# One tile's comparison shared between ScalarE and VectorE in a two-layer graph attention kernel

### Which function is being tuned?

```
seq = (x @ W_seq).reshape(N, 16, 32)
scores = leaky_relu(score1[:, :, None] + score2[:, None, :], 0.2)   # 16 x 2048 x 2048
scores = scores + (1.0 - adj) * MASK_VAL
hidden = einsum('hij,jhd->ihd', softmax(scores), seq)
x = layernorm(x + elu(hidden @ W_out + b_out))
```

### What was edited?

Tile 9 of each unit of layer 0 is compared by two engines: ScalarE does columns 0 to 1,535, VectorE columns 1,536 to 2,047. Tile 9 is now in both lists, `vector_tiles` and `scalar_tiles`; the mask of tiles 8 and 9 waits for both. Layer 1 has no shared tile. Later lines move down by one or two.

```diff
-        self.vector_tiles = vector_tiles
+        self.vector_tiles, self.shared_tile = vector_tiles
-        self.scalar_tiles = [t for t in range(T) if t not in vector_tiles]
+        self.scalar_tiles = [t for t in range(T) if t not in self.vector_tiles or t == self.shared_tile]

-L0 = Layer("l0", 16, 4, (5, 13), (0, 1), (8, 4), 10, 12)
-L1 = Layer("l1", 8, 4, (), (), (8, 8), 4, 4)
+L0 = Layer("l0", 16, 4, ((5, 9, 13), 9), (0, 1), (8, 4), 10, 12)
+L1 = Layer("l1", 8, 4, ((), None), (), (8, 8), 4, 4)

 (ScalarE)
-                    nc.scalar.activation(firsts(lay, t).bitcast(u8),
-                                         row(lay, s % 2), ACT.Identity,
+                    part = slice(0, 3 * N // 4) if t == lay.shared_tile else slice(0, lay.W)
+                    nc.scalar.activation(firsts(lay, t).bitcast(u8)[:, part],
+                                         row(lay, s % 2)[:, part], ACT.Identity,

 (VectorE)
-                    nc.vector.tensor_scalar(firsts(lay, t).bitcast(u8), row(lay, s % 2),
+                    part = slice(3 * N // 4 if t == lay.shared_tile else 0, N)
+                    nc.vector.tensor_scalar(firsts(lay, t).bitcast(u8)[:, part], row(lay, s % 2)[:, part],
```

### Where does the old version spend its time?

One profiled execution on the slowest core, in us unless ns is written; L12 is line 12 of the kernel. 1 busy time (PEld: TensorE's weight loads), 2 busy tenths in 40 slices (PEclk: granted clock), 3 DMA queues, 4 the chain that ended last, 5 costly groups with the idle time before them and its releaser, 6 DMA issues.

```text
span 1053.6 us, 31474 instructions
## 1 busy us (share of the span) xinstructions
PE 1010.7 (96%) x13096; PEld 865.3 (82%) x13096; DVE 863.7 (82%) x1258; ACT 819.2 (78%) x671; POOL 2.7 (0%) x8
## 2 busy tenths in 40 slices
PE   6999999999899999999999989999999999999996
PEld 2469999999899999996554469999999999998442
DVE  4688999999899999996886258888778888777676
ACT  1589999999999999991353289988888888892450
POOL 0000000000000000000000000000000000000000
PEclk9999999999999999999999999999999999999999
DMA  9951111111111111103412121000100001001322
GB/s 353 399 211 43 43 43 43 42 43 43 43 42 43 43 43 43 52 3 124 136 40 80 43 61 42 22 22 21 33 31 22 21 22 41 22 2 61 100 80 80
DMA packets 21277, 70.67 MB, mean 67 GB/s; under 512 B 2865, under 2 KB 3761, under 8 KB 16657
## 3 DMA queue, kind: packets, MB, share of 16 engines
q1 hardware_dynamic: 20432, 67.19, 17.8%
q10 hardware_dynamic: 704, 1.48, 0.4%
HBM read 60.07 MB, written 8.59 MB: 65 GB/s over the span
## 4 chain that ended last, share of the span: by engine, by line
PE 84%; DVE 7%; issue 4%; ACT 3%; DMA 1%; DVEq 1%; ACTq 0%
PE psum L1116 56%; PE psum L1077 9%; PE psum L1195 5%; PE psum L1107 4%; PE psum L1261 3%; PE psum L1238 2%; PE psum L1111 2%; DVE arena L759 2%; PE psum L1157 2%; ACT arena L470 2%; DVE num L787 2%; DMA w_proj<-w_seq 1%; PE psum L1057 1%; PE psum L1273 1%; PE psum L1267 1%
## 5 line engine op out<-in xcount | busy, mean ns | idle before, releaser
L470 ACT ACTIVATE arena<-arena,thr_unit 128x1024 uint8<-128x1024 f32 (+1 forms) x480 | 694.5, 1533 | 5.0 <-PE psum L1116 3.0
L1116 PE MATMUL psum<-arena 128*128 128x100 bf16 (+1 forms) x9472 | 691.8, 224 | 3.6 <-DVE arena L738 1.7
L1116 PEld LDWEIGHTS psum<-arena 128*128 128x128 fp8e4 x9472 | 640.6, 96 | 6.1 <-issue 5.9
L759 DVE SCALAR_TENSOR_TENSOR arena<-arena,near 128x1024 uint32<-128x1024 uint32 (+1 forms) x256 | 244.3, 954 | 50.5 <-ACT arena L470 50.5
L1116 PE MATMUL psum<-arena,w_proj 128*128 128x100 bf16 x1792 | 171.7, 206 | 0.0
L787 DVE TENSOR_REDUCE num<-psum 128x264 f32<-128x792 f32 (+1 forms) x128 | 120.2, 972 | 27.8 <-PE psum L1116 25.6
L1116 PEld LDWEIGHTS psum<-arena,w_proj 128*128 128x128 fp8e4 x1792 | 125.9, 95 | 0.0
L1077 PE MATMUL psum<-w_proj,feat 128*128 128x512 f32 x256 | 114.8, 604 | 8.3 <-DMA w_proj<-w_seq 8.3
L776 DVE TENSOR_SCALAR arena<-arena 128x512 uint32<-128x512 uint32 (+1 forms) x184 | 92.8, 504 | 14.3 <-PE psum L1116 9.2
L1077 PEld LDWEIGHTS psum<-w_proj,feat 128*128 128x128 f32 x256 | 48.7, 194 | 67.5 <-issue 59.2
L1107 PE MATMUL psum<-arena 128*128 128x200 bf16 x512 | 84.5, 252 | 17.0 <-DVE num L787 17.0
(11 more groups left out here) (78 smaller groups left out, 587.9 us busy)
## 6 DMA issues: line engine op xcount, KB each, us to landing
arena<-adjT SPq DMA_DIRECT2D x16, 1024.0 KB, 8.8
arena<-rows SPq DMA_DIRECT2D x15, 1024.0 KB, 4.8
arena<-rows SPq DMA_DIRECT2D x16, 512.0 KB, 3.8
arena<-x SPq DMA_DIRECT2D x16, 256.0 KB, 2.7
x_keep<-arena SPq DMA_DIRECT2D x16, 256.0 KB, 2.1
arena<-x_keep SPq DMA_DIRECT2D x16, 256.0 KB, 2.7
out<-arena SPq DMA_DIRECT2D x16, 256.0 KB, 2.1
feat<-xT SPq DMA_DIRECT2D x3, 1024.0 KB, 13.3
```

What stands on the lines that cost most here:

```text
L470: nc.scalar.activation(firsts(lay, t).bitcast(u8), row(lay, s % 2), ACT.Identity, bias=thr_unit[:, s % 2, 0, t:t + 1], scale=BIG)\
L759: nc.vector.scalar_tensor_tensor(out=tiles, in0=tiles, scalar=SIGNS, in1=near_pair(lay, s, t).bitcast(u32), op0=ALU.bitwise_xor, op1=ALU.b ...
L1116: last = nc.tensor.matmul(bank_out(lay, it, m, m + 1), tiles[m][:, at], src[:, m, :], start=(first and i == 0), stop=(t == T - 1), skip_gr ...
```

### How long did it take before?

| | before |
|---|---|
| median of 3 runs | 1055.63 us (1054.24 to 1055.71) |
| the profiled execution | 1055.33 us, of which its span is 1053.6 us |
| busy share of the span | TensorE 96%, VectorE 82%, ScalarE 78% |
| layer 0's units on TensorE | from about 70 to 484 us |
| layer 1's units on TensorE | from about 624 to 966 us |

### What was expected?

VectorE sets the pace up to unit 5, ScalarE from unit 7. Removing 7.8 us of waits and adding 5.5 us of compares gives 2.3 us less: 1055.33 becomes 1053.0 us, range 1051.0 to 1056.0.

### Faster or slower?

New time over old: 0.9983, so close to no change.

The change takes 1052.46 us (median of 12 runs, 1051.9 to 1056.12) against 1054.45 us for the kernel before (median of 12, 1054.19 to 1056.31): a ratio of 0.9983, 95% interval 0.9975 to 0.999. The medians differ by 2.0 us; the ratio gives about 1.8. That is clear of no change, and a little under the 0.2% (2.1 us) for which the prediction had drawn its line between "faster" and "no difference".

A forecast was written before the change was run, and what follows sets the result against it.

The forecast's parts named there:

- ScalarE sets the pace from unit 6, and 7.8 us of VectorE's waits are for it: Layer 0 before: ScalarE's lead is used up in unit 6; eight mask waits, 7.8 us with lost overlap, are for it.
- The 2.70 us are the jump back, not ScalarE: Before unit 8's first mask: the 2.70 us wait is a stall of VectorE's instruction stream at its loop's jump back.
- The piece costs 0.395 us: VectorE's new 512-column compare at t = 6 holds up the next instruction for 0.395 us, between 0.34 and 0.48.
- VectorE sets the pace throughout, 25.78 us a unit: Layer 0 after the change: VectorE's unit grows from 25.38 to 25.78 us and sets the pace from unit 1 on.
- 2.3 us: To the mask in unit 15: 7.8 us of waits go, 14 x 0.395 = 5.5 us of compares come, 2.3 us earlier.
- TensorE's slow unit behind the jump: TensorE's clock falls again after idling at the jump; a longer VectorE unit gives it 0.4 us more to catch up.
- 1053.0 us: Forecast time of the whole changed kernel, from 1055.33 us for the profiled execution before.
- The reason for the 0.06 us: VectorE's compares: 0.06 us is paid by place, behind a long instruction; one behind a very short reciprocal takes 1.13, not 1.19.
- Chances: Against a 2.1 us line for the whole kernel: faster 0.61, no difference 0.32, slower 0.07.
- The column rate: Rival: VectorE's piece loses its column rate and costs 0.61 us, giving 0.7 us slower, 1056.0 us; chance 0.12.
- ScalarE kept no part of the pace: Rival: ScalarE keeps the pace in layer 0, so its 5.9 us would be the gain, 1049.4 us; chance 0.05.
- further stall of VectorE without a releaser: Rival: VectorE's longer loop body brings two more instruction-stream stalls, 5.4 us, at entry and exit, 1058.4 us; chance 0.07.

The follow-up runs named there:

- experiment 3: Kernel before with one more 512-column VectorE compare in units 1 to 15, read by nobody, ScalarE unchanged: 1054.54 us, ratio 0.9997.
- experiment 2: Kernel before the change, with VectorE's layer-0 loop written out: 1054.68 us, ratio 1.0001 to the kernel before.
- experiment 1: Changed kernel with VectorE's layer-0 loop written out, other engines keeping their loops: 1049.24 us, ratio 0.9946 to the kernel before.
- experiment 5: Changed kernel with VectorE's 512 columns compared in two pieces of 256: 1053.71 us, ratio 0.9993 to the kernel before.

### Why was the prediction right?

- *ScalarE sets the pace from unit 6, and 7.8 us of VectorE's waits are for it.* Shown: experiment 3 puts some 5.5 us of work into these waits for nothing, experiment 2 fills them with the 2.7 us of the stall.
- *The 2.70 us are the jump back, not ScalarE.* Shown by experiments 1 and 2. The Trainium skill's "Runtime: NRT & Kernel Launch", section "Instruction fetch mechanics", has a taken branch wait for a fetch where its target lies outside what is held. The runs agree that the wait belongs to the jump; that it is a fetch, none of them shows.
- *The piece costs 0.395 us.* It does: from start to start the 14 pieces of units 1 to 14 take 5.52 us, 0.39 or 0.40 each. The fixed part of the Trainium skill's "VectorE: DVE Perf Modes", section "Side-by-side: where the cycles go", gave an estimated 0.431; the duration in the row at 151.46 is 0.48, more than that, but the next instruction starts 0.40 us after it.
- *VectorE sets the pace throughout, 25.78 us a unit.* Shown: 25.78 us, no wait for ScalarE, and experiment 1, where taking 2.9 us from VectorE alone shortens the stretch by 3.1.
- *2.3 us.* The stretch shows 1.98. Two small terms were missing in the sum: the stall is 2.93 us instead of 2.70 (0.23), which it had taken as unchanged, and TensorE's slow unit behind the jump cost 0.08, which it had put at nothing. That leaves 2.3 - 0.23 - 0.08 = 2.0 us.
- *1053.0 us.* The median came out 0.5 us lower, though the gain was smaller than forecast. The forecast starts from 1055.33 us, one execution whose start was 0.94 us later than that of the change's trace, and 0.88 us above the later median of 1054.45. So an error of the base and one of the gain partly cancel, and that the time lies so near is in part luck.
- *The reason for the 0.06 us.* The prediction put them down to a long instruction ahead. That did not hold, though it cost the sum nothing. In experiment 5 the second piece stands behind a piece of only 0.34 us and still costs 0.26 us; 256 columns are worth 0.13 (half of the 0.26 to 0.27 for 512), so it has the same fixed 0.13 us as the first. So no long instruction is needed to pay it. The compare at 470.02 in the earlier trace rows stands behind a reciprocal of 0.25 us; whether being so short is what saves the 0.06 us, or something else at that place, stays open.
- *Chances.* 0.61 was put beyond 2.1 us faster. With a centre of 2.3 us that was too sure: terms of two tenths, such as the stall, decide there.

Of the rivals, none occurred. The column rate held: 0.40 us, not 0.61. ScalarE kept no part of the pace. In layer 0 no further stall of VectorE without a releaser appeared, and the one at the jump was 0.23 us longer; one of 6.9 us at the start of layer 1 stands in the trace of before as well as in that of the change.

### What carries over to other kernels?

Where two engines work side by side for many rounds, add up each one's chain over the whole stretch, start to start; the gain of moving work is the smaller of what one is relieved of and what the other has spare after its new work, fixed parts included. So move few whole pieces instead of many small ones, as far as a lead carries over from round to round (here 4.46 us of gain against 1.98), and look for stalls that the present bottleneck hides: writing out VectorE's loop was worth nothing before the change and 3 us after it. To measure tenths, use a stretch between two events that the trace has in both kernels; the start alone varied here by up to 1.7 us, nearly as much as the gain.

### What was not expected of the hardware?

- The stall at VectorE's jump differs from trace to trace: 2.49, 2.70, 2.77, 2.93, 3.11 and 3.32 us in the six kernels with the loop, and not in the order of the body's length (2.77 belongs to the longest body, with two pieces). Neither ScalarE's long run nor VectorE's entry into the loop shows one. There is one trace of each kernel, so whether a kernel repeats its length is not known, and what sets it is open.
- After the change TensorE waits inside a unit for VectorE's seconds, up to 0.5 us, 11 times and 5.4 us in all; the waits of before list none of these in this stretch. TensorE has 25.78 - 24.40 = 1.4 us to spare in a unit, and none of the drains between the first and the last of layer 0 begins with a wait for TensorE, so they cost nothing; but they show that with VectorE at 25.78 us TensorE's products follow close behind it.
